# A new order inside the step of TensorE and ScalarE, and a VectorE inverse root on PSUM operands

### What is the reference?

```python
# layer 0, domain d of the sequence
g = gelu(x @ down_W.T + down_b)                     # 256 -> 64
z = where(valid, g @ expert_W[d].T + expert_b[d], g) + domain_emb[d]
r = z @ up_W.T + up_b + x                           # 64 -> 256
y = (r - mean(r)) * rsqrt(var(r) + 1e-5) * ln_gamma + ln_beta
# layer 1, expert e of the sequence
h = gelu(y @ Wi[e] + bi[e])                         # 256 -> 1024
r = h @ Wo[e] + bo[e] + y                           # 1024 -> 256
out = (r - mean(r)) * rsqrt(var(r) + 1e-12) * gamma[e] + beta[e]
```

### What was edited?

TensorE's down product moves ahead of the transposes of y, the domain product moves ahead of inner half 0, and so the two inner halves follow each other. The wait for the weights of the inner products moves behind the transposes of h. ScalarE does the two Gelu of g before the copy of y transposed. The inverse root keeps its intermediate values, except the guesses, in PSUM, in the bank that holds y transposed; guess * guess * var is worked out as (guess * var) * guess, and by_var is written twice, to PSUM and to SBUF.

```diff
--- before.py
+++ after.py
@@ -196,8 +196,6 @@
         o_sb = sb("o_sb", [P, RING, D])
         stats = sb("stats", [P, 2, 6])
         mv = sb("mv", [P, 2, 2])
-        var = sb("var", [P, 2])
-        eps = sb("eps", [P, 2])
         zero = sb("zero", [1, 1])
         tables_loaded = sb("tables_loaded", [1, 1])
 
@@ -205,10 +203,7 @@
         parts_told = sb("parts_told", [1, 2 * NEXP])
         waited_dve = sb("waited_dve", [1, 1])
         guess = sb("guess", [P, 3, 2])
-        square = sb("square", [P, 2, 2])
-        by_var = sb("by_var", [P, 2])
-        cubic = sb("cubic", [P, 2])
-        by_half = sb("by_half", [P, 2])
+        by_var_sb = sb("by_var_sb", [P, 2])
 
 
         ps_wi = psum("ps_wi", [P, NHALF, BANK])
@@ -218,6 +213,8 @@
         ps_norm = psum("ps_norm", [P, BANK])
         ps_yt = psum("ps_yt", [P, BANK])
 
+        root = ps_yt[:, D:D + 12].rearrange("p (n two) -> p n two", two=2)
+        eps, var, by_guess, by_var, cubic, by_half = [root[:, n, :] for n in range(6)]
         sum0, sum1 = ps_norm[:, 0:D], ps_norm[:, D:2 * D]
         ps_place = ps_norm[0:NSEQ, 0:NEXP]
         ps_count = ps_yt[0:NEXP, 0:1]
@@ -521,10 +518,6 @@
                 if k == 0:
 
                     experts[:] = [code % NEXP for code in neighbours(act, u * RING + (CODE + 1), [NCODE - 1] * RING)]
-                if has(t, 2):
-
-                    wait(act, s_yt, pair - 1)
-                    nc.scalar.activation(yt_hi[:], ps_yt[:, 0:D], ACT.Copy).then_inc(s_yhi, 1)
                 if has(t, 0):
 
                     wait(act, s_down, pair + 1)
@@ -534,6 +527,10 @@
                                                     bias=small_part("down_b")[half])
                     last.then_inc(s_g, 1)
 
+                if has(t, 2):
+
+                    wait(act, s_yt, pair - 1)
+                    nc.scalar.activation(yt_hi[:], ps_yt[:, 0:D], ACT.Copy).then_inc(s_yhi, 1)
                 def inner_gelu(n, expert):
 
                     wait(act, s_ht, (pair - 3) * NHALF + n + 1)
@@ -694,7 +691,7 @@
 
 
             nc.vector.memset(mv[:], 0.0).then_inc(s_o, 1)
-            nc.vector.memset(by_half[:], 0.0).then_inc(s_wo_read, 1)
+            nc.vector.memset(by_half, 0.0).then_inc(s_wo_read, 1)
             for k in range(RING):
 
                 nc.vector.memset(o_sb[0:1, k, 0:1], 0.0).then_inc(s_out[k], 1)
@@ -786,7 +783,7 @@
                 if has(t, LAG):
                     wait(dve, s_mean1, pair - LAG + 1)
 
-                linked(nc.vector.tensor_tensor(var[:], mv[:, :, 1], eps[:], ALU.add))
+                linked(nc.vector.tensor_tensor(var, mv[:, :, 1], eps, ALU.add))
                 if has(t, LAG):
                     gamma_at = places[k] * D
                     nc.vector.scalar_tensor_tensor(sum1, sum1, mv[:, 0, 0:1], gamma_sb[:, ds(gamma_at, D)],
@@ -794,31 +791,32 @@
                 if drained:
                     low(1)
                 wait_linked()
-                linked(nc.vector.tensor_scalar(guess[:, 0, :].bitcast(I32), var[:].bitcast(I32), -0.5, ROOT_MAGIC,
+                linked(nc.vector.tensor_scalar(guess[:, 0, :].bitcast(I32), var.bitcast(I32), -0.5, ROOT_MAGIC,
                                                ALU.mult, ALU.add))
                 wait_linked()
-                linked(nc.vector.tensor_tensor(square[:, 0, :], guess[:, 0, :], guess[:, 0, :], ALU.mult))
+                linked(nc.vector.tensor_tensor(by_guess, guess[:, 0, :], var, ALU.mult))
 
                 wait_linked()
-                linked(nc.vector.tensor_tensor(by_var[:], square[:, 0, :], var[:], ALU.mult))
+                nc.vector.tensor_tensor(by_var, by_guess, guess[:, 0, :], ALU.mult)
+                linked(nc.vector.tensor_tensor(by_var_sb[:], by_guess, guess[:, 0, :], ALU.mult))
                 if not drained:
                     low(0)
                 wait_linked()
-                linked(nc.vector.scalar_tensor_tensor(cubic[:], by_var[:], -10.0 / 3.0 * ROOT_GUESS ** 2,
-                                                      by_var[:], ALU.add, ALU.mult))
+                linked(nc.vector.scalar_tensor_tensor(cubic, by_var, -10.0 / 3.0 * ROOT_GUESS ** 2,
+                                                      by_var_sb[:], ALU.add, ALU.mult))
                 wait_linked()
-                linked(nc.vector.scalar_tensor_tensor(guess[:, 1, :], cubic[:], 5.0 * ROOT_GUESS ** 4, guess[:, 0, :],
+                linked(nc.vector.scalar_tensor_tensor(guess[:, 1, :], cubic, 5.0 * ROOT_GUESS ** 4, guess[:, 0, :],
                                                       ALU.add, ALU.mult))
                 domains_low()
 
                 wait_linked()
-                linked(nc.vector.tensor_tensor(square[:, 1, :], guess[:, 1, :], guess[:, 1, :], ALU.mult))
+                linked(nc.vector.tensor_tensor(by_guess, guess[:, 1, :], var, ALU.mult))
                 wait_linked()
-                linked(nc.vector.scalar_tensor_tensor(by_half[:], square[:, 1, :], -0.5, var[:], ALU.mult, ALU.mult))
+                linked(nc.vector.scalar_tensor_tensor(by_half, by_guess, -0.5, guess[:, 1, :], ALU.mult, ALU.mult))
                 if not drained:
                     low(1)
                 wait_linked()
-                linked(nc.vector.scalar_tensor_tensor(guess[:, 2, :], by_half[:], 1.5, guess[:, 1, :],
+                linked(nc.vector.scalar_tensor_tensor(guess[:, 2, :], by_half, 1.5, guess[:, 1, :],
                                                       ALU.add, ALU.mult))
                 assert done[0] == NORM_STEPS
                 wait_linked()
@@ -953,6 +951,15 @@
                     wait(pe, s_x_used, pair - 1)
                     mm(ps_wo[:, D:2 * D], z_parts[:], up_hi[:], start=True, stop=False)
                     mm(ps_wo[:, D:2 * D], z_rows[:], up_rest[:], start=False, stop=True).then_inc(s_up, 1)
+                if has(t, 0):
+
+
+                    wait(pe, s_xt[k], (u + 1) * LOADS)
+                    wait(pe, s_g, pair)
+                    for c in range(NDC):
+                        last = mm(ps_l0[:, 0:P], down_sb[:, c * 2 * A:(c + 1) * 2 * A], xt_sb[:, k, :, c, :], start=(c == 0),
+                                  stop=(c == NDC - 1))
+                    last.then_inc(s_down, 1)
                 if has(t, 2):
 
                     wait(pe, s_y, pair - 1)
@@ -961,34 +968,21 @@
                         last = nc.tensor.transpose(ps_yt[:, c * P:c * P + P],
                                                    y_sb[:, (k - 2) % RING, c * P:c * P + P], ident)
                     last.then_inc(s_yt, 1)
-                if has(t, 0):
-
-
-                    wait(pe, s_xt[k], (u + 1) * LOADS)
-                    wait(pe, s_g, pair)
-                    for c in range(NDC):
-                        last = mm(ps_l0[:, 0:P], down_sb[:, c * 2 * A:(c + 1) * 2 * A], xt_sb[:, k, :, c, :], start=(c == 0),
-                                  stop=(c == NDC - 1))
-                    last.then_inc(s_down, 1)
                 if t == 2:
 
                     pe.wait_ge(s_hot, 1)
-                if has(t, 2):
-
-                    pe.wait_ge(s_wi_split, wi_rank + 1)
-                    wait(pe, s_inner, (pair - 3) * NHALF + NHALF)
                 if has(t, 3) and not drained:
                     inner_transposes()
-                if has(t, 2):
-                    inner(pair - 2, 0, wi_at)
                 if has(t, 0):
-
-
 
                     wait(pe, s_dw[k], (u + 1) * LOADS)
                     wait(pe, s_g, pair + 1)
                     mm(ps_l0[:, P:2 * P], dw_sb[:, k, :], g_sb[:], start=True, stop=True).then_inc(s_exp, 1)
                 if has(t, 2):
+
+                    pe.wait_ge(s_wi_split, wi_rank + 1)
+                    wait(pe, s_inner, (pair - 3) * NHALF + NHALF)
+                    inner(pair - 2, 0, wi_at)
                     inner(pair - 2, 1, wi_at)
 
             iterations(pe, step, 0, NPAIR + LAG, TURNS)
```

### Where does the old version spend its time?

One profiled execution on the slowest core, in us unless ns is written; L12 is line 12 of the kernel. 1 busy time (PEld: TensorE's weight loads), 2 busy tenths in 40 slices (PEclk: granted clock), 3 DMA queues, 4 the chain that ended last, 5 costly groups with the idle time before them and its releaser, 6 DMA issues.

```text
span 332.5 us, 9459 instructions
## 1 busy us (share of the span) xinstructions
PE 296.4 (89%) x2008; PEld 269.4 (81%) x2009; DVE 268.0 (81%) x914; ACT 226.9 (68%) x692; POOL 75.6 (23%) x100
## 2 busy tenths in 40 slices
PE   0637999999999999999889998999799999999990
PEld 0425899989998899899879987999699999999980
DVE  2677778888889888988977898788968888888865
ACT  1162877777777777777677777777767777777760
POOL 1205331433325151505332351205400000000000
PEclk9999999999999999999999999999999999999997
DMA  4858996999699979998996999678972222200101
GB/s 140 226 164 284 332 245 132 309 352 220 133 374 320 219 212 361 277 211 285 355 231 169 364 308 217 200 216 238 260 168 71 74 56 55 55 19 21 26 18 32
DMA packets 44575, 66.09 MB, mean 199 GB/s; under 512 B 5713, under 2 KB 36177, under 8 KB 42769
## 3 DMA queue, kind: packets, MB, share of 16 engines
q0 software_dynamic: 16320, 48.24, 53.6%
q1 hardware_dynamic: 27872, 17.37, 21.9%
q10 hardware_dynamic: 368, 0.33, 0.4%
HBM read 46.51 MB, written 4.72 MB: 154 GB/s over the span
## 4 chain that ended last, share of the span: by engine, by line
PE 74%; DVE 11%; issue 6%; DMA 5%; ACT 1%; POOL 1%; ACTq 0%; DVEq 0%; SPq 0%
PE ps_wo L914 9%; PE ps_wo L909 9%; PE ps_wi L884 9%; PE ps_wo L910 9%; PE ps_wi L885 9%; PE ps_wi L889 9%; PE ps_ht L926 8%; PE ps_l L970 4%; DMA wo_raw<-in_wo 3%; PE ps_yt L961 3%; PE ps_l L990 2%; DMA sort_sb<-in_sort_c 2%; DVE guess L821 2%; PE ps_wo L937 1%; PE ps_wo L954 1%
## 5 line engine op out<-in xcount | busy, mean ns | idle before, releaser
L542 ACT ACTIVATE ps_ht<-ps_ht,small_sb 128x128 f32<-128x128 f32 x288 | 80.0, 345 | 2.0 <-PE ps_ht L926 1.2
L909 PE MATMUL ps_wo<-wo_sb,ht_hi 128*128 x288 | 73.2, 286 | 0.3
L910 PE MATMUL ps_wo<-wo_sb,ht_hi 128*128 x288 | 72.5, 283 | 0.0
L884 PE MATMUL ps_wi<-wi_sb,yt_hi 128*128 x144 | 63.2, 439 | 0.0
L527 ACT ACTIVATE yt_hi<-ps_yt 128x256 fp32r<-128x256 f32 x36 | 13.8, 383 | 65.7 <-PE ps_yt L961 65.7
L885 PE MATMUL ps_wi<-wi_sb,yt_hi 128*128 x144 | 57.3, 398 | 0.0
L909 PEld LDWEIGHTS ps_wo<-wo_sb,ht_hi 128*128 128x128 f32 x288 | 54.9, 191 | 2.7 <-issue 1.2
L910 PEld LDWEIGHTS ps_wo<-wo_sb,ht_hi 128*128 128x128 f32 x288 | 55.0, 191 | 0.0
L728 DVE TENSOR_TENSOR ht_lo<-ps_ht,ht_hi 128x512 fp32r<-128x512 f32 x72 | 49.8, 691 | 3.3 <-ACT ht_hi L549 1.6
L914 PE MATMUL ps_wo<-wo_sb,ht_lo 128*128 x288 | 46.9, 285 | 1.1 <-DVE ht_lo L728 1.1
L889 PE MATMUL ps_wi<-wi_sb,yt_lo 128*128 x144 | 45.1, 394 | 0.0
(11 more groups left out here) (139 smaller groups left out, 497.2 us busy)
## 6 DMA issues: line engine op xcount, KB each, us to landing
wi_raw<-in_wi POOLq DMA_DIRECT2D x8, 1024.0 KB, 5.7
wo_raw<-in_wo POOLq DMA_DIRECT2D x8, 1024.0 KB, 8.8
wi_sb<-in_wi POOLq DMA_DIRECT2D x7, 1024.0 KB, 10.5
wo_sb<-in_wo POOLq DMA_DIRECT2D x7, 1024.0 KB, 14.8
wi_sb<-wi_raw POOLq DMA_DIRECT2D x7, 1024.0 KB, 9.1
wo_sb<-wo_raw POOLq DMA_DIRECT2D x7, 1024.0 KB, 9.6
xt_sb<-in_x_t SPq DMA_DIRECT2D x72, 64.0 KB, 5.4
x_sb<-in_x SPq DMA_DIRECT2D x72, 64.0 KB, 5.8
```

Of the source, the lines that this page charges most:

```text
L542: last = nc.scalar.activation(ps_ht[:, n, cols], ps_ht[:, n, cols], ACT.Gelu, bias=bi_sb[:, ds(expert * NIC + (n * CPB + c), 1)])
L884: mm(o, yt_hi[:, rows], wi_sb[:, ds(at + (c * INNER + n * BANK), BANK)], start=(c == 0), stop=False)
L909: mm(o, ht_hi[:, c * P:c * P + P], wo_sb[:, ds(wo_at + c * D, D)], start=False, stop=False)
L910: mm(o, ht_hi[:, c * P:c * P + P], wo_sb[:, ds(wo_at + (WSZ + c * D), D)], start=False, stop=False)
```

### What were the times without the change?

| what | value |
|---|---|
| median of 3 runs | 333.36 us (332.56 to 335.92) |
| profiled execution | 334.2 us, span 332.5 us |
| busy: PE, DVE, ACT | 296.4, 268.0, 226.9 us |
| granted TensorE clock, mean | 0.993 |
| a usual step, from bo_sb's product (L937) to the next | 179.86 to 187.62 us |
| first such product | 40.6 us |
| starts of two dependent small operations, VectorE | 27.23 and 27.43 us |
| 8x1 operation on a PSUM operand (L624), on SBUF alone (L623) | 0.14 us each |
| 64x8 operation on a PSUM operand (L633), on SBUF alone (L641) | 0.16 us each |
| TensorE waits, ps_wo L954 for z_parts | 2.4 us, 2 times |
| TensorE waits, ps_l L990 for g_sb | 1.8 us, 2 times |
| TensorE waits, ps_yt L961 for y_sb | 5.6 us, 9 times in all; 2.5 us, 3 times from 40 to 310 us |

### Did it help?

Run time went up by 3.6%.

The changed kernel takes 346.22 us (median of 4 runs, 344.75 to 347.08) against 333.71 us (332.56 to 335.92): 1.036 times as long, 95% interval 1.030 to 1.043. It is slower, and slower than the forecast range.

A forecast was written before the change was run, and what follows sets the result against it. TensorE, issuing back to back at 7.76 us a pair, was taken as the bound, with only waits to move. 333.4 + 3 (usual steps) + 5 (turns) - 3 (fill) gave about 338 us; predicted 337.5, range 328.5 to 343.5.

The forecast's parts named there:

- TensorE's own step at no change: Usual loop step: TensorE issues back to back, 7.76 us a pair; all products and transposes are kept, so nothing changes.
- VectorE would start its subtraction 0.48 us late: Usual step: the copy of y transposed ends near 184.8 instead of 183.9 us, VectorE starts near 184.85 instead of 184.36.
- About 0.1 us of waiting for the low part in a usual step, about 3 us: Usual steps: VectorE 0.64 us late at the second low part eats the 0.50 us margin; 28 steps, about 3 us.
- Eight turns give about 5 us: Loop turns: no margin (197.89 against 197.95 us), so about 0.6 us is passed on whole; eight turns, about 5 us.
- The fill saves about 3 us: Fill: early domain and down products save about 3 us of TensorE's waits for z_parts (2.4), g (1.8) and y.
- some 3 us: Fill: the time TensorE was said to have waited for y in the kernel before.
- PSUM operands buy nothing I can see: VectorE's inverse root: small operations with a PSUM operand took 0.14 to 0.16 us, as those without; no gain.

### Why was the prediction wrong?

The forecast was 337.5 us (328.5 to 343.5), slower with a chance of 0.53; measured were 346.2 us against 333.7. The direction was right by luck: the terms that gave it, waits for VectorE in usual steps and at turns, did not come, and a term that the forecast had at nothing did. The range failed by 2.7 us.

**The cause.** TensorE now waits in every step for yt_hi, the high part of y transposed, which ScalarE writes 0.9 us later than before. TensorE has no slack in a usual step. In the old order ScalarE did yt_hi right after the transposes of y, and inner half 0 loaded its weights 0.63 us after yt_hi was done, without a gap. In the new one g's two Gelu (0.63 us) come first, and the domain product stands ahead of inner half 0. In the changed kernel's trace yt_hi ends at 185.40 us, at just the time when TensorE is through with the domain product's weights, and the load follows 0.29 us behind, in each of the 36 pairs. That makes the step 8.07 us instead of 7.77: 9.6 of the 12.2 us between the profiled spans. Two runs show it. With g done in a single Gelu (whose values are not the right ones), so that yt_hi is ready earlier, the step is 7.74 us and the kernel takes 325.5 us; about half of what it gains is this step, and of the rest the larger part is shorter loads of the indices at the turns. With both orders changed but the old inverse root it takes 345.8 us, as much as the changed kernel.

**The step that failed: following the late copy to one reader only.** The forecast put TensorE's own step at no change, as it keeps every product; that term measured 9.6 us. It said that the copy of y transposed would end 0.9 us later, and that VectorE would start its subtraction 0.48 us late. That held: against the end of the up product they come 0.9 and 0.46 us later. But it looked only at VectorE, asked whether the low parts would come in time, and never asked the same of TensorE's own read of yt_hi. The trace of the kernel before had the pieces: 0.45 us down product, 0.21 y transposes, 0.88 h transposes and 0.22 domain product add to 1.76 us after the up product, and the weights are loaded 0.1 us ahead of their product, so the copy was needed at 1.66 us; in the changed kernel it ends at 1.68. That looks like just enough. What it leaves out is the way from a finished semaphore to a loaded weight: 0.19 us in the kernel with only ScalarE's order changed, where TensorE surely waits for the copy, and 0.29 us in the changed kernel.

**The place of the waits, not priced.** The diff moved two waits, for the split weights and for h_sb, from ahead of the h transposes to just ahead of inner half 0. With them alone put back the load follows the copy by 0.19 us, the step 7.97 and the kernel takes 338.6 us. So these two waits, satisfied long before, cost nothing in their new place where the copy was early (the single Gelu's step is 7.74 us), and 0.10 us a step where it was late.

**"About 0.1 us of waiting for the low part in a usual step, about 3 us": mis-sized, near nothing.** The low part of the second half of h ends 0.36 us ahead of its load. The longer step gives VectorE back 0.30 us, and the second writing of by_var lengthens the root by 0.07 us where the forecast took 0.16. TensorE's weight loads wait for ht_lo three times from 40 to 310 us, 0.7 us in all, and before it was 1.7.

**"Eight turns give about 5 us": the wrong wait.** All time beyond the usual step grew by 0.9 us, and not by waits for VectorE: TensorE's products waited 2.5 us for y_sb in three waits and 1.1 us for ht_lo before, and none of it is left. The forecast took the margin of nothing that it read at 197.95 us for that of every turn. But there a negation of weights on GpSimd had held a small VectorE operation for 0.9 us at 193.65, as the last section shows; at the same place of turns with none held ahead of it (131.4 and 265.6 us) the low part ended 0.5 us before its load, as in a usual step. Each of the three waits for y_sb, too, comes 1.9 to 2.3 us behind such a held operation. What grew instead were TensorE's loads of its indices, by 1.6 us in sum, and 1.5 us came of a stretch of 3.4 us in which TensorE was granted 1.2 instead of 2.4 GHz.

**"The fill saves about 3 us": the other way.** The first outer product starts 1.3 us later; counted from the first down product it is 1.4 us, and 0.9 with both orders changed and the old root. The wait for z_parts stayed (2.4 us before, 2.5 after), and the domain product, moved forward, waits for g three times instead of twice (2.0 us against 1.8). For y there was little to save: the "some 3 us" came of a row of 5.6 us in which each wait of TensorE's products and of its weight loads counts, less one of 2.5 us that has the products alone. The products waited 0.4 us for y in the fill.

**"PSUM operands buy nothing I can see": wrong.** The rows compared were of quiet moments. With the root on PSUM as the only change the kernel takes 328.1 us against 333.4, 0.977 times (0.965 to 0.988). Each link is no faster: the last operation's median is 150 ns against 151, and where nothing stands between, an operation starts 0.18 to 0.20 us behind the one whose result it reads, in PSUM as in SBUF. It is the rare long one that goes. Under the new orders no gain is seen: with the old root they take 345.8 us, with the new one 346.2; why is not shown.

### What carries over to other kernels?

When a copy moves later, list every reader of what it writes, and for each set its need against the new end plus the time from semaphore to the next weight load, here 0.19 to 0.29 us; a margin of nothing on the saturated engine is a loss in every step. Work on another engine between a transpose and the product that reads it needs something long of TensorE's own behind which to hide: the old order had an inner half between yt_hi and the domain product, and exchanging the order of either engine alone cost 22 to 25 us, in one run each. Put waits that are long satisfied ahead of other work, not beside the wait that comes last.

### What did the runs show that was not expected?

**Small VectorE operations are held by GpSimd.** The timelines of GpSimd and VectorE in the kernel before:

```profile
106.31 1.90 POOL L458 TENSOR_SCALAR wo_sb<-wo_sb 128x2048 fp32r<-128x2048 f32 x1 [1.61 <-DMA wo_sb<-in_wo]
...
192.78 1.91 POOL L458 TENSOR_SCALAR wi_sb<-wi_sb 128x2048 fp32r<-128x2048 f32 x1 [6.68 <-DMA wi_sb<-in_wi]
...
197.17 1.90 POOL L458 TENSOR_SCALAR wo_sb<-wo_sb 128x2048 fp32r<-128x2048 f32 x1 [1.25 <-DMA wo_sb<-in_wo]
...
106.61 1.61 DVE L821 SCALAR_TENSOR_TENSOR guess<-by_half,guess 128x2 f32<-128x2 f32 x1
...
193.65 1.04 DVE L789 TENSOR_TENSOR var<-mv,eps 128x2 f32<-128x2 f32 x1
...
197.81 1.27 DVE L821 SCALAR_TENSOR_TENSOR guess<-by_half,guess 128x2 f32<-128x2 f32 x1
```

An operation on 128x2 elements takes 1.04 us and ends at 194.69, as GpSimd's negation does; the next one ends at 199.08, GpSimd at 199.07. All 10 long ones end within 0.01 us of a negation's end, and all have two operands in SBUF. With one operand of each pair in PSUM, 37 operations on 128x2 elements started during negations in the kernel with the PSUM root alone, 30 of them of the root, and none was held. TensorE feels it where the held operation stands ahead of what it waits for: 2.3 us behind the one at 106.61 us it has waited 1.14 us for y_sb. The Trainium skill, GPSIMD Engine Reference, Specifications, says that GpSimd's SBUF interfaces are shared with VectorE, with contention for instructions with two SBUF inputs; the traces agree, up to 1.8 us for one operation. The second writing of by_var, to SBUF, fits this: cubic reads by_var twice and would otherwise have no mixed pair. No run has a pair with both operands in PSUM.

**Loading the indices costs TensorE 0.8 us or up to 3.** At a turn TensorE's queue loads its indices; rows of that instruction (min/median/max in ns) of the changed kernel and of the one with a single Gelu:

```profile
L336 PEldq TENSOR_LOAD <-idx x10: 816/1522/2789, 15.3 to 312.2; - x10
```

```profile
L336 PEldq TENSOR_LOAD <-idx x10: 814/819/1013, 14.3 to 289.1; - x10
```

This is most of the waiting marked "issue" ahead of the step's first product, and most of the difference in time beyond usual between these two kernels: 9.2 us, of which the sums of the ten loads (16.5 and 8.4 us) make up 8.1. It is not so between all: with ScalarE's order alone two loads are long, and the time beyond usual is 14.5 us. A long load goes with a DMA that accumulates weights in SBUF: in the kernel before, the load at 202.47 us took 2.6 us while two were under way, the one issued at 195.00 and the one issued at 199.38. In the eight profiled executions together 26 of the 80 loads took over 1.5 us, and all 26 began 1.2 to 7.2 us after the issue of such a DMA and ahead of its landing; no other load began there. That this is the cause was read from the times of the traces only, and no run took the accumulation away. It means that a change in the step's length also moves the turns against the weights' traffic, which can give or take several microseconds.
